# Seven slot tiles a step instead of eight in a gated linear attention and mixture-of-experts kernel, with the last pass behind them

### What is the reference?

```python
xn = _layernorm(x, axis=-1)
# attention
q, k, v = split(xn @ Wq), split(xn @ Wk * SCALE), split(xn @ Wv)
gate = silu(xn @ Wg + bg)
log_gate = log_sigmoid(split(xn @ Wg1 @ Wg2)) / 16
state = state * exp(log_gate_t)[..., None] + k_t[..., :, None] * v_t[..., None, :]   # for each token
o_t = einsum('bhd,bhde->bhe', q_t, state)
s = (gate * head_norm(o)) @ Wo
# experts
topk_vals, topk_idx = top_k(xn @ router_w.T, 2)
h = gelu(einsum('td,edf->etf', xn, w1))
out_all = einsum('etf,efd->etd', h, w2)
g = silu(sum over the two of softmax(topk_vals) * out_all[topk_idx])
x + s * g
```

### What was edited?

Each step from step 3 on gets seven slot tiles, and its place 7 gets none. The 91 tiles now fill steps 3 to 15. The arithmetic of the last pass begins at place 4 of step 16 instead of place 0 of step 15, two blocks a place, with the last two blocks later.

```diff
-LAST_PASS_STEP = 15
+UNITS = 7
...
         def units(step, e, ahead):
 
-            u = 8 * (step - FIRST_STEP) + e + ahead
-            return u if 0 <= u < SLOTS else None
+            at = 8 * (step - FIRST_STEP) + e + ahead
+            u = UNITS * (at // 8) + at % 8
+            return u if at % 8 < UNITS and 0 <= u < SLOTS else None
 
         def last_pass(step, e):
 
-            def due(b):
-                return max(8 * LAST_PASS_STEP + b // 2, 8 * (b + 3))
-            return [b for b in range(blocks) if min(due(b), 8 * STEPS - 1) == 8 * step + e]
+            first = 8 * LAST_UNIT_STEP + UNITS + 5
+            return [b for b in range(blocks) if max(first + b // 2, 8 * (b + 2) + 7) == 8 * step + e]
...
-        LAST_UNIT_STEP = FIRST_STEP + (SLOTS + 7) // 8
+        LAST_UNIT_STEP = FIRST_STEP + (SLOTS + UNITS - 1) // UNITS - 1
```

### Where does the old version spend its time?

How to read it: one execution, slowest core, us unless ns; L and a number is a source line. 1 busy time by engine, 2 the same in 40 slices (tenths; PEclk the granted TensorE clock), 3 DMA queues, 4 the chain that set the end, 5 groups by cost and what they waited for, 6 DMA issues and landing times.

```text
span 629.5 us, 12084 instructions
## 1 busy us (share of the span) xinstructions
PE 422.8 (67%) x3192; PEld 289.8 (46%) x3192; DVE 331.2 (53%) x802; ACT 298.6 (47%) x621; POOL 291.5 (46%) x324
## 2 busy tenths in 40 slices
PE   0311133526669898989898989889988989854242
PEld 0211112212237666666666766666666666521121
DVE  7454636455735353636453636354645454639761
ACT  0752625823344636464646464645554555640220
POOL 4116665687330444545443535352626172754521
PEclk9999999968758989999989999989898989967575
DMA  6931111023210110101111111111111111025801
GB/s 172 263 100 34 35 35 35 27 68 103 78 27 1 31 41 27 43 27 45 30 41 27 39 32 39 31 39 32 35 36 31 36 35 32 22 79 173 243 20 33
DMA packets 56255, 35.80 MB, mean 57 GB/s; under 512 B 6985, under 2 KB 53714, under 8 KB 56194
## 3 DMA queue, kind: packets, MB, share of 16 engines
q1 hardware_dynamic: 51234, 24.77, 14.5%
q0 software_dynamic: 4960, 10.27, 5.2%
HBM read 16.87 MB, written 18.14 MB: 56 GB/s over the span
## 4 chain that ended last, share of the span: by engine, by line
PE 46%; issue 20%; ACT 11%; POOL 11%; DVE 7%; SPq 1%; DMA 1%; POOLq 0%; ACTq 0%; DVEq 0%
PE y_ps L1070 14%; PE state_ps L1002 8%; POOL slots L392 6%; PE h_ps L1060 4%; ACT L506 2%; PE h_ps L1062 2%; PE h_ps L1061 2%; ACT L477 2%; PE misc_ps L1117 2%; POOL rstd L386 2%; PE turn_ps L1042 2%; ACT xn L454 2%; PE misc_ps L944 1%; PE misc_ps L1026 1%; PE misc_ps L945 1%
## 5 line engine op out<-in xcount | busy, mean ns | idle before, releaser
L420 POOL DMA_INDIRECT mixed<-silu,slot x91 | 89.3, 982 | 168.9 <-DVE silu L859 158.1
L1070 PE MATMUL y_ps<-w_sb,h_act 128*128 x728 | 110.2, 297 | 14.6 <-ACT h_act L506 14.0
L850 DVE SCALAR_TENSOR_TENSOR mix<-y_ps,slot,ya 128x128 f32<-128x128 f32 x91 | 31.9, 350 | 159.0 <-ACT ya L511 159.0
L1070 PEld LDWEIGHTS y_ps<-w_sb,h_act 128*128 128x128 f32 x728 | 93.4, 201 | 24.5 <-issue 17.6
L1060 PE MATMUL h_ps<-slot_t,w_hi 128*128 128x128 f16 x364 | 76.1, 223 | 24.3 <-issue 12.8
L1002 PE MATMUL state_ps<-kv,tri 128*128 128x512 f32 x128 | 77.9, 694 | 13.7 <-DVE qs L799 13.5
L392 POOL DMA_INDIRECT slots<-row,place_u x64 | 64.4, 1007 | 41.2 <-DVE place_u L734 22.8
L506 ACT ACTIVATE h_act<-h_ps 128x512 f32<-128x512 f32 x91 | 54.3, 597 | 56.3 <-PE h_ps L1062 55.9
L1061 PE MATMUL h_ps<-slot_t,w_hi 128*128 128x128 f16 x364 | 75.3, 221 | 0.0
L1062 PE MATMUL h_ps<-slot_t,w_lo 128*128 128x128 f16 x364 | 75.2, 220 | 0.0
L953 PE MATMUL turn_ps<-ident,row 128*128 128x128 f16 x128 | 16.3, 308 | 78.8 <-ACT xt L465 40.1
(11 more groups left out here) (213 smaller groups left out, 850.0 us busy)
## 6 DMA issues: line engine op xcount, KB each, us to landing
slot<-slots SPq DMA_DIRECT2D x91, 65.5 KB, 1.8
xs<-in_L_attn_inputs_dram SPq DMA_DIRECT2D x32, 128.0 KB, 2.7
back<-mixed SPq DMA_DIRECT2D x32, 128.0 KB, 2.5
out_dram<-xs SPq DMA_DIRECT2D x32, 128.0 KB, 2.2
slots<-pad SPq DMA_DIRECT2D x55, 65.5 KB, 2.3
mixed<-silu,slot POOLq DMA_INDIRECT x91, 2.2
w_raw<-in_L_ffn_w_dram SPq DMA_DIRECT2D x1, 1024.0 KB, 6.8
w_sb<-in_L_ffn_w_dram SPq DMA_DIRECT2D x2, 512.0 KB, 8.5
```

The lines of the kernel that those rows point to most:

```text
L420: pool.indirect_dma_start(mixed[:, :], bass.IndirectOffsetOnAxis(slot[u % RING][:, TOKEN:TOKEN + 1].bitcast(U32), 0), silu[u // 2 % (RING ...
L1070: m = pe.matmul(y_ps[u % 2][:, i * P:(i + 1) * P], h_act[u % 3][:, (2 * i + f) * P:(2 * i + f + 1) * P], w2_sb[f][:, bass.ds(experts[u][i] ...
```

### What were the times without the change?

| what | value |
|---|---|
| time, median of 3 runs | 627.92 us |
| profiled execution: time, span | 631.26 us, 629.5 us |
| TensorE matmul busy | 422.8 us (67%) |
| VectorE, ScalarE, GpSimd busy | 331.2, 298.6, 291.5 us |
| TensorE's mean granted clock | 0.897 |
| chain that ended last, by engine | TensorE 46%, issue 20%, ScalarE 11%, GpSimd 11%, VectorE 7% |

### Did it help?

The edit cost 1.2% of the run time.

The kernel takes 636.44 us (median of 4 runs, 635.0 to 637.85) against 629.0 us before in the same comparison: 1.0121 times as long, with a 95% interval of 1.0065 to 1.0178. It was forecast at 616 us and faster; it is slower.

What follows compares the result with a forecast made beforehand. TensorE was taken to bound the slot-tile steps, the last pass the end: steps 3 to 15 385 us, step 16 at 572.5, first load 580, pass 34.4 to 614, stores 3, about 617 profiled. Predicted 616, 8 in 10 between 604 and 628.

Steps and rivals of the forecast that it cites:

- the forecast of 617: End in the profile: first load of the last pass at 580, 34.4 us to 614, some 3 us for last stores.
- TensorE bounds the steps, so less work in a step shortens it: Steps 3 to 14: TensorE is busy 27.2 us of 30; seven tiles take 29.5 us where eight took 32.0.
- The eighth tile is worth an estimated 2.5 us: In each full step: taking out the eighth tile was estimated to save 2.5 us, leaving 29.5 us for seven tiles.
- The slope from the step with three tiles: Step 14 before the change: 24.4 us, five tiles fewer saved 7.6, or 1.5 each, called a lower bound.
- The gelu of the last tile stands behind the exponentials, so its wait goes: In ScalarE's order the eighth tile's gelu follows the exponentials; given with the estimate of 2.5 us for that tile.
- Step 16 starts 25 us earlier, at 572.5: Steps 3 to 15 take 30.9 + 12 x 29.5 = 385 us instead of 409.9, so step 16 starts at about 572.5.
- The last pass sets the end, and runs 34.4 us from its first load at 244 GB/s: After the last scatter: 8.4 MB from 580 to 614, some 3 us for stores; the recurrence alone would end at 604.5.
- Ends slower if a tile is worth only 1.5 us, at 631 us: Slower case: with a tile worth only 1.5 us, step 16 starts at 585.5 and the end is 631; slower had chance 0.11.

### Why was the prediction wrong?

**The main cause.** The change was forecast at 616 us and took 636.44 us, 1.0121 times the time before. The tile that it takes out of each step was the wrong one to take. It stood at place 7, the last of a step. There its down projection on TensorE covered the time in which GpSimd makes the key decay, an outer product and the query decay, in this order. The past sums, TensorE's first recurrence work in the next step, need the query decay. Without that tile they wait 2.8 us for the query decay in each step (30.9 us in 11 steps). Before, they did not wait in the full steps; TensorE waited 1.3 us for the tile's gelu instead. So a step got only 1.28 us shorter (32.05 to 30.77 us): TensorE's busy time fell by 2.3 us a step (28.5 to 26.2) and its idle time grew by 1.0 (3.5 to 4.5). Steps 3 to 15 gave 13.5 us, and from the start of step 16, with the last pass behind all tiles, 19.4 us more were needed than before. Of the 19.1 us by which the profiled end (636.1 us) missed the forecast of 617, 12.2 are the later start of step 16 and 6.9 the longer tail behind it.

**How it was shown.** With seven tiles a step, the empty place at 3 instead of 7 and the scatter of place 6 behind the decays on GpSimd, the past sums did not wait in any full step, a step took 29.2 us, and the kernel took 621.77 us, 0.9844 times the time before. With the same order of the scatter and the empty place at 7, the wait was there, a step took 30.6 us and the kernel 637.43 us, 1.0163 times the time before; 1.2 of the 1.4 us between the two steps is TensorE's idle time. The empty place at 3 without that order took 653.11 us: in every other step a late scatter stood in front of the key decay on GpSimd, and the past sums waited some 3.7 us. With the empty place at 7 and the query decay put before the outer product, TensorE's waits fell by 1.1 us a step, step 16 came 13.5 us earlier, and the kernel took 625.98 us. That last exchange is not a proof by itself: with eight tiles it also shortened the step, from 32.0 to 30.6 us (616.18 us), where no full step had such a wait.

**The steps of the prediction, one by one.**

- *TensorE bounds the steps, so less work in a step shortens it.* This is the step that failed, and the price of a tile below is its term. TensorE was busy 27.2 us of 30, but at the turn of the step it was one tile away from waiting 2.8 us for GpSimd. The trace before showed that wait at the two turns without a tile at place 7 (6.18 us into step 15, 8.68 into step 16). A busy share says what a step holds on average, not what stands behind the work that is taken out.
- *The eighth tile is worth an estimated 2.5 us.* It was worth 1.28 us at place 7. The size was near for a tile whose loss opens no such wait: 32.05 - 29.2 = 2.8 us with the empty place at 3 and the scatter behind the decays. TensorE's busy time makes 2.6 of it; the scatter's order was not run with eight tiles, so the rest may be that order's. The slope from the step with three tiles, 1.5 us a tile (1.6 by the marks at 541.57 and 565.38), was called a lower bound. It was none: that step ended with the past sums waiting 6.18 us, and the true price at place 7 lay below it.
- *The gelu of the last tile stands behind the exponentials, so its wait goes.* Right: 12.7 us in 10 steps became none. That is 1.3 us a step against 2.8 for the new wait, and the prediction named only the first.
- *Step 16 starts 25 us earlier, at 572.5.* It started 12.8 us earlier (584.7 instead of 597.5), for the reason above.
- *The last pass sets the end, and runs 34.4 us from its first load at 244 GB/s.* The mechanism and this size were right: the first load was issued at 593.56 and the last sum ended at 627.42, 33.9 us later, and 229 to 249 GB/s moved between 594 and 624 us. From the start of step 16 to the end it took 51.4 us, forecast as 44.5. The miss is mostly what follows the last sum: 8.7 us, put at some 3. The trace of the kernel before had the same 8.7 us (its last sum began at 620.16, took 0.69, and the end was 629.5). The first load also came 8.9 us into step 16 instead of 7.2.
- *Ends slower if a tile is worth only 1.5 us, at 631 us* (its own terms add up to 630). That way came: step 16 started at 584.7 us, where this case had 585.5, and the longer tail put the end at 636.1.

**The rule of the last pass.** With eight tiles and the new rule (the pass's arithmetic from place 5 of step 15 instead of place 0) the kernel took 632.98 us, 1.01 times the time before (1.0031 to 1.0169): step 15 got 7.1 us shorter, with 6 of the pass's 16 sums before step 16 instead of 13, and the tail 8.1 us longer. So at least 7.1 us of the 32.1 of the empty step 15 were the pass's, and that time was not lost, since the pass had to run somewhere. Under the new rule the times with seven tiles a step (1.0121) and with eight (1.01) can't be told apart: with seven, step 16 starts 5.0 us earlier (584.66 against 589.67), but the tail behind it is 11.3 us longer (51.4 against 40.1). How much of the 1.2% of the whole change is this rule's can't be separated: with seven tiles the last scatter comes in step 16 and the pass's loads stand behind it, and the old start was not tried with them.

### What carries over to other kernels?

Before work is taken out of the busiest engine's list, look at what that engine reaches next and when its inputs are ready: work that covers another engine's latency is worth only what is left after the wait that it uncovers. Where a schedule has a choice, leave the hole where the next instruction's inputs have been ready for longest (two places were tried here, 3 and 7, and a step differed by 1.4 us), and look at every in-order engine for what the hole shifts in front of the critical operation. What is shifted to the end of the program has to be added up to its very end: here 8.7 us followed the last sum.

### What did the runs show of the hardware?

Two operations on VectorE and GpSimd took longer where they met. The multiplication of line 829 on VectorE took 0.68 us in all 11 steps looked at of the kernel before. In the changed kernel it took 1.49 us in six of 11 steps, where it starts during GpSimd's outer product, and 1.21 us in the other five, where it starts during the query decay. GpSimd's query decay went from 0.72 us to 1.17 in the six and 0.91 in the five, and that lies on the path that TensorE waits for. With the empty place at 3 and the scatter behind the decays the two did not overlap, and took 0.68 and 0.73 us. The Trainium skill (SBUF — State Buffer, Who interferes with whom) says that a VectorE instruction with two SBUF inputs contends with a GpSimd instruction that reads SBUF. These rows agree, since both inputs of line 829 and those of the GpSimd operations are in SBUF. No run separated this 0.2 to 0.45 us from the rest of the 2.8 us.

The wait also came with a lower clock. TensorE's mean granted clock over the full steps was 0.96 with eight tiles, 0.91 in both runs in which it waited 2.8 us at each turn of a step, and 0.97 where that wait was gone; in the slices of the page it falls in about every other slice in the changed kernel. That clock cost little here: over eleven whole steps with as many matmuls (2279) TensorE was busy 26.1 us a step at 0.91 (empty place at 7) and 25.9 at 0.97 (empty place at 3), so 0.2 of the 1.4 us between them is longer busy time and 1.2 is idle time.
